# Tokens and context loaded group by group during the first stage, and one pair of copies moved at the second stage's head

## The diff under test

Only the first two groups of tokens are loaded at the start. Group g+2 is loaded once the scores of half of group g are done, and the context of group g right behind it, each pair after the one before has landed; VectorE waits for its group of tokens in every group. The two late weights (`rawv2`, `rawo2`) are asked for once the first scores are done, ahead of the five small vectors. At the second stage's head `copy_over` is moved ahead of the two `vo_ev`.

```diff
-        x_in = [sem(f"x_in{i}") for i in range(3)]
+        x_in = [sem(f"x_in{i}") for i in range(2)]
...
-        x_cut = [0, GB, 4 * GB, NB] if NB > 4 * GB else [0, GB, 2 * GB, NB]
...
-                def load_x(c):
-                    even, odd = slice(x_cut[c], x_cut[c + 1], 2), slice(x_cut[c] + 1, x_cut[c + 1], 2)
-                    sp.dma_start(X[:, even, :], x[even].rearrange("b s d -> s b d")).then_inc(x_in[c], 16)
+                def load_x(g):
+                    even, odd = slice(g * GB, (g + 1) * GB, 2), slice(g * GB + 1, (g + 1) * GB, 2)
+                    done = x_in[min(g, 1)]
+                    sp.dma_start(X[:, even, :], x[even].rearrange("b s d -> s b d")).then_inc(done, 16)
                     for here, there in (S_HALVES, S_HALVES[::-1]):
-                        sp.dma_start(X[here, odd, :], x[odd, there].rearrange("b s d -> s b d")).then_inc(x_in[c], 16)
+                        sp.dma_start(X[here, odd, :], x[odd, there].rearrange("b s d -> s b d")).then_inc(done, 16)
+                def load_ctx(g):
+                    part = slice(g * GB, (g + 1) * GB)
+                    sp.dma_start(CX[:, part, :], ctx_in[part].rearrange("b c d -> c b d")).then_inc(ctx_loaded, 16)
...
                 load_x(1)
-                load_x(2)
+
+                sp.wait_ge(t_mm, 4)
+                sp.wait_ge(a_done, 2)
+                sp.dma_start(rawv2[:], wkv2[:, INNER:2 * INNER]).then_inc(w_in["wv2"], 16)
+                sp.dma_start(rawo2[:].rearrange("r (p d) -> r p d", d=D),
+                             wo2.rearrange("(p r) d -> r p d", r=128)).then_inc(w_in["wo2"], 16)
                 for dst, src in ((lnl_w_sb, lnl_w), (lnl_b_sb, lnl_b), (lnc_w_sb, lnc_w), (lnc_b_sb, lnc_b),
                                  (bo_sb, bo2)):
                     sp.dma_start(dst[:], src.rearrange("(d o) -> d o", o=1)).then_inc(small_in, 16)
-                sp.wait_ge(t_mm, 4)
-                sp.dma_start(rawv2[:], wkv2[:, INNER:2 * INNER]).then_inc(w_in["wv2"], 16)
-                sp.dma_start(rawo2[:].rearrange("r (p d) -> r p d", d=D),
-                             wo2.rearrange("(p r) d -> r p d", r=128)).then_inc(w_in["wo2"], 16)
                 sp.wait_ge(p_mm, len(dests))
                 sp.wait_ge(s_lo, 2)
-                sp.dma_start(CX, ctx_in.rearrange("b c d -> c b d")).then_inc(ctx_loaded, 16)
-                sp.wait_ge(x_in[2], X_PARTS)
+                for g in range(NG):
+                    if g < NG - 2:
+                        sp.wait_ge(a_done, 2 * (NP * g + NP // 2))
+                        sp.wait_ge(x_in[1], X_PARTS * (g + 1))
+                        load_x(g + 2)
+                    load_ctx(g)
+                    sp.wait_ge(ctx_loaded, 16 * (g + 1))
+                sp.wait_ge(x_in[1], X_PARTS * (NG - 1))
                 sp.wait_ge(small_in, 5 * 16)
...
                         if p == 0 and not last:
-                            if first:
-                                dve.wait_ge(x_in[1], X_PARTS)
+                            dve.wait_ge(x_in[1], X_PARTS * (g + 1))
                             ln_stats(dve, g + 1, g + 1)
...
-                            dve.wait_ge(ctx_loaded, 16)
+                            dve.wait_ge(ctx_loaded, 16 * NG)
                             factor_ctx(dve, 0, 0)
...
                 group(0, True, False)
-                dve.wait_ge(x_in[2], X_PARTS)
                 with dve.Fori(1, NG - 1) as g:
...
                 def head_values():
                     v_ev(1, 0, 1, B_MISC, vb_ev)
+                    act.wait_ge(ctn_ready, 1)
+                    copy_over()
                     vo_ev(0, 2, P_VB, vb_ev)
                     vo_ev(1, 3, P_TB, vb_ev)
-                    act.wait_ge(ctn_ready, 1)
-                    copy_over()
```

## The program it belongs to

```python
def _L0_attn_ref(x, Wq, Wk, Wv, Wo, proj):      # 16 heads of 64
    q = elu((x @ Wq).heads @ proj) + 1          # k the same, v without the map
    # causal linear attention: num = q . sum(k v), den = q . sum(k) + 1e-6
    return (num / den) @ Wo
def _L0_xattn_ref(latents, context, ...):
    lat, ctx = layernorm(latents), layernorm(context)
    attn = softmax(clip(q(lat) @ k(ctx).T * 64 ** -0.5, -11, 11))
    return (attn @ v(ctx)) @ Wo + bo
x = x + _L0_attn_ref(_layernorm(x), Wq, Wk, Wv, Wo, proj)
x = x + _L0_xattn_ref(_layernorm(x), ctx_1024, ...)
x = x + einsum('bsi,oi->bso', _layernorm(x), sign(weight))
```

## The kernel as it stood

| what | value |
|---|---|
| median of three runs | 1326.53 us (1326.13 to 1331.77) |
| profiled execution, time and span | 1333.67 us, 1331.8 us |
| TensorE (PE) busy | 1293.3 us, 97% |
| VectorE (DVE), ScalarE (ACT), GpSimd (POOL) busy | 79%, 74%, 35% |
| DMA, first and second fortieth of the span | 247 and 87 GB/s |
| DMA over the span | 29.39 MB, mean 22 GB/s |
| granted TensorE clock over the span | 0.991 |

### Its profile

How to read it: one execution, slowest core, us unless ns; L and a number is a source line. 1 busy time by engine, 2 the same in 40 slices (tenths; PEclk the granted TensorE clock), 3 DMA queues, 4 the chain that set the end, 5 groups by cost and what they waited for, 6 DMA issues and landing times.

```text
span 1331.8 us, 46763 instructions
## 1 busy us (share of the span) xinstructions
PE 1293.3 (97%) x18133; PEld 1079.0 (81%) x18133; DVE 1057.7 (79%) x2486; ACT 990.8 (74%) x2008; POOL 463.6 (35%) x462
## 2 busy tenths in 40 slices
PE   7999999999999999999988999999999999999995
PEld 6788888888888888888777888888888888888884
DVE  4687777877778777778767888889888888898873
ACT  6687777777777877777757777777777777777772
POOL 2232223232222322232324544444545434445431
PEclk9899999999999999999999999999999999999997
DMA  9300000000000000000000011110001111000110
GB/s 247 87 2 2 0 0 0 0 0 0 0 0 0 0 0 0 0 0 0 1 2 27 27 34 33 33 32 22 17 30 33 33 33 33 27 26 14 33 34 16
DMA packets 41825, 29.39 MB, mean 22 GB/s; under 512 B 3195, under 2 KB 36923, under 8 KB 41787
## 3 DMA queue, kind: packets, MB, share of 16 engines
q1 hardware_dynamic: 41627, 28.82, 7.9%
q10 hardware_dynamic: 160, 0.03, 0.0%
HBM read 17.83 MB, written 11.01 MB: 22 GB/s over the span
## 4 chain that ended last, share of the span: by engine, by line
PE 91%; issue 5%; ACT 2%; POOL 1%; DVE 1%; POOLq 0%; ACTq 0%
PE PS L352 11%; PE PS L1102 9%; PE PS L354 9%; PE PS L353 9%; PE PS L434 8%; PE PS L1104 8%; PE PS L1103 8%; PE PS L426 6%; PE PS L1246 5%; PE PS L1226 4%; PE PS L485 4%; PE PS L1161 3%; PE PS L1133 2%; PE PS L1167 2%; PE PS L1234 1%
## 5 line engine op out<-in xcount | busy, mean ns | idle before, releaser
L765 POOL TENSOR_TENSOR fqk_space<-f_space 128x512 f32<-128x512 f32 x128 | 164.6, 1286 | 471.2 <-ACT f_space L629 471.2
L1074 POOL TENSOR_TENSOR b_pm<-b_e,b_rsum 128x1024 f32<-128x1024 f32 x64 | 122.6, 1915 | 342.3 <-DVE b_rsum L1576 342.3
L626 ACT ACTIVATE f_space<-PS 128x512 f32<-128x512 f32 x128 | 76.6, 599 | 151.1 <-PE PS L354 151.1
L804 DVE TENSOR_TENSOR a_am<-PS,causal 128x512 f32<-128x512 f32 x256 | 164.3, 683 | 31.0 <-PE PS L426 31.0
L822 DVE TENSOR_TENSOR a_ot_lo<-PS,a_ot_hi 128x512 fp32r<-128x512 f32 x128 | 88.5, 691 | 89.7 <-ACT a_ot_hi L648 89.6
L434 PEld LDWEIGHTS PS<-a_v,a_am 64*64 64x64 f32 x6144 | 119.4, 134 | 48.1 <-issue 48.0
L434 PE MATMUL PS<-a_v,a_am 64*64 64x65 f32 x6144 | 143.4, 222 | 6.7 <-DVE a_on L817 2.5
L1554 DVE TENSOR_TENSOR w_space<-PS,w_space 128x308 fp32r<-128x308 f32 x256 | 110.6, 472 | 36.2 <-ACT w_space L1376 36.2
L352 PE MATMUL PS<-x_space,w_space 128*128 128x512 f32 x256 | 125.2, 489 | 0.4 <-ACT f_space L627 0.3
L426 PE MATMUL PS<-fqk_space 64*64 64x128 f32 (+1 forms) x4096 | 110.6, 245 | 5.0 <-issue 5.0
L1414 ACT ACTIVATE b_e<-PS 128x308 f32<-128x308 f32 x256 | 106.7, 434 | 4.4 <-PE PS L1104 3.0
(11 more groups left out here) (180 smaller groups left out, 3615.8 us busy)
## 6 DMA issues: line engine op xcount, KB each, us to landing
vo_there<-rawv SPq DMA_DIRECT2D x64, 104.0 KB
b_vo<-vo_there SPq DMA_DIRECT2D x32, 208.0 KB
CX<-in_ctx SPq DMA_DIRECT2D x1, 2464.0 KB
out_x<-X SPq DMA_DIRECT2D x16, 128.0 KB, 1.9
out_x<-X SPq DMA_DIRECT2D x32, 64.0 KB, 2.1
X<-in_x SPq DMA_DIRECT2D x2, 768.0 KB, 13.3
rawv<-in_L_attn_Wq SPq DMA_DIRECT2D x1, 512.0 KB, 3.7
rawo<-in_L_attn_Wk SPq DMA_DIRECT2D x1, 512.0 KB, 4.7
```

The costliest lines, as they stand in the source:

```text
L765: pool.tensor_tensor(fq[:, p % 2], e_q[:], r_q[:], ALU.add).then_inc(fq_done, 1)
L804: dve.tensor_tensor(am[:, p % 2, j].rearrange("k (c e) s -> k c e s", e=2), PS[:, B_A + j, :].rearrange("k (c e s) -> k c e s", e=2, s=S), ...
L1074: pool.tensor_tensor(pm[:, q % 2].rearrange("s p i b c -> s (p i) b c"), keys, factor.broadcast_to([128, 2 * QH, 2, KM]), ALU.mult).then_i ...
```

## Timing with the edit

About level: a run takes 0.26% less time than it did.

With the change the kernel takes 1323.80 us (median of 18 executions, 1322.54 to 1328.31) against 1327.06 us before (18 executions, 1324.87 to 1335.78), a ratio of 0.9974 with a 95% interval of 0.9962 to 0.9985. It is 3.3 us faster; 8.2 us were forecast. The profiled execution of after took 1322.54 us, that of before 1333.67 us: 11.1 us lie between the two traces, but only 3.3 us between the medians.

What follows compares the result with a forecast made beforehand. TensorE was taken to bound the kernel in its steady stretches (97% of the span). The terms 3.5 + 2.5 + 0.8 + 1.4 = 8.2 us saved gave a forecast of 1318.3 us, range 1314.5 to 1323.5.

Steps and rivals of the forecast that it cites:

- 6.0 us for the tokens: TensorE at the start, 28 to about 40 us: 3.5 us of a 4.17 us wait and 2.5 us of slow clock won.
- half clock: Granted clock of 0.50 from 34 to about 40 us, after the early wait: worth 3 us, of which 2.5 counted.
- The context: TensorE between 55 and 60 us: 0.8 us back of 1.03 us lost, with the context loaded in pieces.
- The copies: Second stage's head: context copies put ahead fall into ScalarE's 1.07 us wait; about 1.4 of TensorE's 1.44 us wait go.
- The way to the other side: Loop: small transfers cost about 1 us in each of 14 groups, 2.2 us won, 1338 us; chance of slower 0.05.

## Looking back

### Why the prediction was right about the places and wrong about the size

**The main cause of the outcome.** The change won 3.3 us (1323.80 against 1327.06 us) and not 8.2 us because the largest loss it removes, a stall of TensorE at the start while all tokens are loaded at once, is not a fixed cost. It was read off one trace, of an execution of 1333.67 us, 7 us above the median of its kernel, and by estimate it costs 6.1 us there but 2.0 us in the mean of five traces. What every traced execution of the kernel before loses is smaller and lies elsewhere: 1.44 us at the second stage's head and 0.9 to 1.4 us behind the context's single transfer. These two make 2.3 to 2.8 of the 3.3 us.

**The step that failed: 6.0 us for the tokens (3.5 of the stall, 2.5 of the half clock behind it).** The first trace of the kernel before had a wait of 4.17 us on issue under 236 GB/s and a granted clock of 0.50 behind it, and the forecast took that as the rule. Two further traces of the unchanged kernel had that kind of wait at 1.79 us, with a shorter half clock, and at 0.96 us with none; two kernels that also load the tokens in bulk had none. VectorE's first residual, the addition that ends the first group near 95 us, comes behind all that the first 60 us can delay. With all loads by groups it comes at 92.86 us; against that, the five executions with bulk tokens (three of the kernel before, one with only the copies moved, one with only the context by groups) are late by 6.9, 3.4, 3.3, 1.0 and -0.1 us. In the first four TensorE's wait behind the context's single transfer makes 0.87, 1.38, 1.40 and 1.02 us of that, so by estimate the tokens cost 6.1, 2.0, 1.9, 0.0 and -0.1 us, 2.0 us in the mean: 6.0 us fit the execution that was read, and that was the worst draw of five. The warning stood in the times: 1333.67 us for the profiled execution beside a median of 1326.53 us.

**The mechanism, instructions that arrive late behind saturated transfers, fits the later traces; it is inferred.** TensorE's wait has no engine and no semaphore behind it. The profile has a queue of its own for instructions, 28 packets with 0.46 MB, some 16 KB each. In the worst execution its first packet came at 29 us, while the data queue alone took 123% of the 16 engines' time in that microsecond; in the other three that load tokens and context in bulk it came at 25 or 26 us, in those with the tokens by groups between 19 and 23 us. With only the context by groups it came at 20 us in spite of the bulk, and that execution had no stall. TensorE resumed at 33.06, 37.23 and 36.79 us in the three executions that stalled, behind a packet at 29 us in the first and at 34 us in the other two. By the packets' times in the traces, each of these three waits ends 1.4 to 1.9 us after such a packet was through, and each of the five waits behind the context's single transfer 1.3 to 1.5 us after one. That packet, the fourth of the queue, is found between 50 and 56 us with the single transfer and at 47 or 48 us with the context by groups, where the wait is gone. Not every wait on issue is of this kind: with the whole change waits of 1.0, 0.7 and 1.2 us are left near 42, 46 and 674 us, 2.4 us or more behind the last such packet. A second instruction queue, with ten packets of 8 KB, has its first packet after the kernel's first microsecond at 34.95 us in the worst execution, after TensorE had resumed. That the 16 KB packets are TensorE's is inferred from this order; the rows do not name the engine. The Trainium skill says in "DMA: Bandwidth & Descriptors", section "Queues, rings and completion order", that each DMA engine goes round the queues that have work for it, a whole packet at a time; a block of instructions then has to take its turn among the data. Its coming at 29 us instead of 19 agrees in direction; how long one turn takes no run here shows. The Trainium skill's "Runtime: NRT & Kernel Launch", section "Terms", says that instructions are refilled in blocks of 16 KiB; the 0.46 MB in 28 packets agree.

**What the bulk of tokens does to the distribution.** Of 120 executions of kernels that load the tokens at once, 27 took over 1328.6 us. Of 40 that load them by groups, none did; the longest was 1328.57 us, and the bound was set just above it afterwards. The long executions are rarer with the tokens by groups, while the median moves little: with the tokens by groups alone the kernel took 1326.53 us against 1326.60 us. That it is the stall at the start which makes executions long is not shown. The slowest that was traced, 1333.67 us, lost some 6 us there, but the one traced with the context by groups alone, 3.0 us above the median of its kernel, lost nothing at the start and 3.4 us at the first stage's end.

**The context: right place, size somewhat low.** Forecast were 0.8 us back of the 1.03 us idle between 55 and 60 us. In the five traces with the context in one piece TensorE waits 0.87 to 1.40 us at one place between 51 and 59 us. With the context in one piece and all else as with the loads of the change, TensorE waits 1.4 us on issue near 53 us and the first residual comes 1.40 us later (94.26 against 92.86 us); with the context by groups that wait is gone in all three traces. With the context by groups alone the kernel took 1323.58 us against 1326.37 us, ratio 0.9987 (0.9966 to 1.0008).

**The copies: right in the traces.** Forecast were 1.4 us. With the two context copies ahead of the product copies and nothing else changed, the wait of 1.44 us before TensorE's first feature product is gone, and the stretch from the first stage's last residual to the second stage's first falls from 55.6 to 54.1 us. The median falls from 1326.60 to 1325.08 us; the ratio of 0.9996 (0.9983 to 1.0009) does not settle it.

**The feared cost of the small transfers: none.** The way to the other side was 1 us of delay in each of 14 groups, with the late weights keeping the stall at the start. From the first residual to the fourteenth, 13 groups of the first stage, the kernel before takes 529.26 us (629.05 - 99.79) and the kernel after 529.57 us (622.01 - 92.44): 0.3 us in all. The gain was not paid back group by group, and in none of the three traces with the weights early and the tokens by groups is there a stall between 28 and 40 us.

**What stays open.** The worth of the tokens lies somewhere between 0 and 2 us: the five draws average 2.0 us at the start, while the medians with the tokens by groups alone show 0.1 us (ratio 0.9991, 0.9975 to 1.0006). The same kernel measured against itself came out at ratios of 1.0012 and 1.0008, with medians up to 1.6 us apart, so as much between two such sets of executions is not told apart here. The context alone (2.8 us) and the copies alone (1.5 us) add up to more than the 3.3 us of the whole change; that lies within this scatter.

### What to carry to other kernels

Suspect late instructions where a stall ends on issue while the transfers are saturated, and look at when the packets of the instruction queue came; bulk that isn't needed yet is better not loaded under straight-line code that runs for the first time. Before a wait is priced from a trace, compare the profiled execution's own time with the median: what the trace shows beyond the median is partly its own bad luck, and a stall at a place with nothing behind it is the first suspect. Where a change removes such a stall, look for its worth in the long executions as well as in the median.

### What the runs showed that was not expected

The half clock follows some waits and not others of the same kind at the same place: behind 1.79 us of idle time the second 512-column product took 0.63 us, behind 0.96 us it took 0.39 us.

Executions of this kernel also drift apart at places that no edit touched. The last group takes 27.2 us from one residual to the next in the second trace of before and with the copies alone, and 28.4 to 28.8 us in the other six; in those six the granted clock is at 0.5 for a stretch between 1297 and 1311 us, ahead of the half clock with which all eight traces end. A group of the second stage takes 38.13 us in some rounds of the loop and 38.31 us in others: from the second to the fifteenth residual of that stage it took 496.23 us in the second trace of before and 497.82 us with the copies alone. At the first stage's end a wait on issue is in every trace. With the context alone it is 2.0 us long (1.2 us in the others), with stretches at half clock around it, and the last group of that stage takes 27.96 us between two residuals; in the first two traces of before, with a half clock too, 26.07 and 25.75 us, and in the other five, at full clock, 24.5 us. These differences are 1.2 to 3.4 us, as large as a third of what the whole change won or more.
